# The order of two VectorE jobs in the even half steps of attention: pair maximum and waiting low part

## The diff under test

In the even half steps, VectorE does the low part (and, in half step 6, the output sum) that is left from the half step before ahead of the pair maximum; it did it behind. The odd half steps keep their order.

```diff
+                def finish(slots, b, par, half, kind):
+                    for slot in slots:
+                        if slot[0] in "kq":
+                            job(b + 1, 1 - par, slot, kind, b)
+                        if slot[0] == "o":
+                            output_sum(b - 1, 1 - par, half if par == 1 else half - 1, kind, b)
+
                 def body(b, par, half, kind):
                     late = []
                     for s in range(HEADS):
                         if s % 2 == 0:
+                            finish(late, b, par, half, kind)
                             row_max(b, s)
                         else:
...
-                        for slot in late:
-                            if slot[0] in "kq":
-                                job(b + 1, 1 - par, slot, kind, b)
-                            if slot[0] == "o":
-                                output_sum(b - 1, 1 - par, half if par == 1 else half - 1, kind, b)
+                        if s % 2 == 1:
+                            finish(late, b, par, half, kind)
                         late = step_slots(s, kind != "last", kind != "first")
```

## The computation

```python
q = heads(layernorm(x) @ Wq)        # 16 heads, 64 wide
k = heads(context @ Wk)             # 361 keys
v = heads(context @ Wv)
attn = softmax(q @ k.T * scale)     # 100 x 361 per head; masked in the second attention
x = x + merge(attn @ v) @ Wo + bo
```

## Where the time went without the edit

| what | value |
|---|---|
| median of 3 runs | 3535.58 us (3535.47 to 3536.03) |
| the profiled execution | 3532.74 us, span 3530.8 us |
| mean granted TensorE clock | 0.915 |
| PE busy | 2854.7 us (81%) |
| VectorE (DVE) busy | 1967.3 us (56%) |
| ScalarE (ACT) busy | 1596.0 us (45%) |
| GpSimd (POOL) busy | 1087.2 us (31%) |

### Its profile

The page is one execution under the profiler, slowest core; times in us unless marked ns, Lnnn a source line. Parts: engine busy times, 40 slices in busy tenths (PEclk is TensorE's granted clock), DMA queues, the critical chain, the costliest instruction groups (busy, mean ns, idle before and its releaser), DMA issues. The chain is left out here.

```text
span 3530.8 us, 78984 instructions
## 1 busy us (share of the span) xinstructions
PE 2854.7 (81%) x25545; PEld 1853.3 (52%) x25546; DVE 1967.3 (56%) x5006; ACT 1596.0 (45%) x4199; POOL 1087.2 (31%) x1909
## 2 busy tenths in 40 slices
PE   6998998998998810888888768888888888889646
PEld 3655665665666510555555525555555555555412
DVE  4666666666666557222222246666666566666598
ACT  4455454454555432333333335455455455555333
POOL 3333333333333200222222134333334333333212
PEclk9999999999999955889999859999999999999875
DMA  2000000000000063000000160000000000000201
GB/s 72 16 19 13 14 18 13 16 17 13 20 13 15 5 202 117 25 25 24 25 25 25 33 203 13 16 18 13 14 18 13 14 18 13 13 16 12 67 0 38
DMA packets 80231, 111.62 MB, mean 32 GB/s; under 512 B 9067, under 2 KB 66363, under 8 KB 79627
## 3 DMA queue, kind: packets, MB, share of 16 engines
q1 hardware_dynamic: 74666, 95.48, 8.7%
q0 software_dynamic: 5472, 14.95, 1.3%
HBM read 86.54 MB, written 23.86 MB: 31 GB/s over the span
## 5 line engine op out<-in xcount | busy, mean ns | idle before, releaser
L326 POOL TENSOR_SCALAR att_probs<-att_probs,att_rinv 100x361 f32<-100x361 f32 x1024 | 577.0, 576 | 1343.2 <-DVE att_rinv L532 1340.1
L538 DVE COPY att_pt<-att_ptps 128x300 f32<-128x300 f32 x1024 | 433.1, 464 | 335.6 <-PE att_ptps L697 334.5
L432 ACT ACTIVATE att_probs<-att_masked,att_negmax 100x361 f32<-100x361 f32 x512 | 301.5, 590 | 467.4 <-DVE att_negmax L524 467.4
L432 ACT ACTIVATE att_probs<-att_score,att_negmax 100x361 f32<-100x361 f32 x512 | 283.1, 558 | 393.5 <-DVE att_negmax L527 393.5
L524 DVE CUSTOM_DVE_ANT_0 att_masked<-att_score,att_maskb 100x361 f32<-100x361 f32 x512 | 252.7, 532 | 244.7 <-PE att_score L688 241.7
L715 PE MATMUL att_av<-att_pt,att_v 128*64 128x100 f32 (+1 forms) x6144 | 379.0, 258 | 3.0 <-DVE att_pt L538 2.8
L527 DVE TENSOR_REDUCE att_negmax<-att_score 100x2 f32<-100x722 f32 x256 | 231.8, 905 | 227.4 <-PE att_score L688 227.3
L648 PE MATMUL att_ring<-att_c_hi,att_wkv_hi 128*128 128x361 f16 x512 | 170.0, 332 | 230.4 <-DVE att_k_lo L508 205.6
L697 PE MATMUL att_ptps<-att_ident,att_probs 100*128 100x100 f32 x3072 | 352.8, 250 | 3.3 <-POOL att_probs L326 2.8
L715 PEld LDWEIGHTS att_av<-att_pt,att_v 128*64 128x64 f32 (+1 forms) x6144 | 278.5, 137 | 142.4 <-issue 136.6
L697 PEld LDWEIGHTS att_ptps<-att_ident,att_probs 100*128 100x128 f32 x3072 | 310.2, 141 | 54.5 <-POOL att_probs L326 6.2
(11 more groups left out here) (280 smaller groups left out, 6774.2 us busy)
## 6 DMA issues: line engine op xcount, KB each, us to landing
route_w_stage<-in_moe_w SPq DMA_DIRECT2D x64, 316.0 KB, 3.3
att_c_main<-in_ctx_main SPq DMA_DIRECT2D x64, 180.5 KB, 2.6
att_c_rem<-in_ctx_rem SPq DMA_DIRECT2D x64, 180.5 KB, 2.7
rows<-att_out SPq DMA_DIRECT2D x64, 100.0 KB
sum_y<-moe_y SPq DMA_DIRECT2D x10, 640.0 KB, 9.6
att_x<-in_x SPq DMA_DIRECT2D x32, 100.0 KB
route_x<-rows SPq DMA_DIRECT2D x5, 640.0 KB, 5.4
moe_xn<-route_xn SPq DMA_DIRECT2D x5, 640.0 KB, 3.8
```

Of the source, the lines that this page charges most:

```text
L326: nc.gpsimd.tensor_scalar(probs[:, h % 4, 0:KEYS], probs[:, h % 4, 0:KEYS], rinv[:, h:h + 1], 1.0, ALU.mult, ALU.mult).then_inc(norm_done, 1)
L432: nc.scalar.activation(probs[:, h % 4, 0:KEYS], src, ACT.Exp, scale=sign, bias=negmax[:, h:h + 1], accum_out=rowsum[:, h:h + 1]).then_inc( ...
L538: nc.vector.tensor_copy(pt_sb[:, h % PT_RING, :], pt_ps[h % 2][:, 0:KEY_TILES * SEQ]).then_inc(pt_done, 1)
```

## A guess before measuring

TensorE was taken to run nearly without gaps except waits at k projections; 0.91 - 0.5, about 0.4 to 0.5 us per body, gave about 27 us over two attentions of 31 bodies: 3509 us, 8 in 10 between 3475 and 3542 us.

## Timing with the edit

Change in run time: +0.9%.

The changed kernel takes 3568.62 us (3566.72 to 3571.05, 4 runs), before 3535.52 us: ratio 1.009, 95% interval 1.0075 to 1.0105, so 33.1 us slower, where the forecast was 27 us faster. The profiled execution has a span of 3566.4 us at a mean granted clock of 0.886 (before 3530.8 us and 0.915).

What follows compares the result with a forecast made beforehand.

Steps and rivals of the forecast that it cites:

- Which waits go: In the attentions, the low part first removes TensorE's waits before k3 and k6: 0.61 + 0.91 = 1.52 us per body.
- What is lost again: Half steps 2 and 4: maximum 0.52 us later, gain before k3 lost before k4, k5 starts some 0.5 us later.
- The sum at an unchanged clock: Over two attentions of 31 bodies: 0.91 - 0.5, about 0.4 to 0.5 us per body, about 27 us gained.
- The step that failed: the clock: At k5 and the output projection: the 27 us gain included no term for more falls of TensorE's clock.
- The rival: Remaining waits bunch before k4 and k5, clock falls in more bodies: 1 us per body, about 3565 us; slower: 0.17.

## Review

### Why the prediction was wrong

The main cause of the slower time: TensorE's clock falls to its lower level, 1.2 GHz, at k5 and the output projection in 22 and 30 of 30 bodies (first and second attention), where it fell in 10 and 5 before. With 24 matmuls that nothing reads put ahead of k5, where TensorE waits, the clock fell there in none of these bodies. VectorE's order was left alone and k5 started no earlier, and the changed kernel took 3475.4 us instead of 3568.6 us.

Point by point:

- **Which waits go: right.** The prediction said that TensorE's waits for low parts before k3 and k6 vanish. They did; from the scores of half step 6 to k6 it is 1.27 us in both attentions, before 2.23 and 2.39 us. So did a wait that it does not name, before the transposed x (0.31 and 0.79 us on average before).
- **What is lost again: right in kind.** It said that half steps 2 and 4 delay their maximum by the length of a low part, that the gain before k3 is lost in the wait before k4, and that k5 starts some 0.5 us later. It starts 0.51 and 0.29 us later. In the first attention the wait before k4 hardly grew (0.41 to 0.47 us on average); most of the delay shows as a wait that the prediction had not named: the scores of half step 4 for the exponentials, with 34.0 us before all scores of the first attention, where it was 5.6 us.
- **The sum at an unchanged clock: right.** It said 0.4 to 0.5 us a body and 27 us in all. With the same filler ahead of k5 in both kernels, so that k5 and the output projection run at full clock in both, the exchange is worth 31.7 us (3475.4 against 3507.1 us). The changed kernel still has 16 falls between k4 and k5 there, in the second attention, and the other has none, so 31.7 us is if anything too little.
- **The step that failed: the clock.** The sum took k5 and the output projection at the speed of before. From the start of k5 to the scores of half step 6 it took 0.63 us a body more in the first attention and 1.86 us in the second, 31 x 2.49 = 77 us, against about 40 us gained by the waits. That is a loss of 37 us; the two attentions grew by 38.4 us in the profiled execution, and the medians differ by 33.1 us. The trace before had shown the clock falling in a third of the bodies of the first attention. This stretch took 3.99 us there on average and takes 3.49 us at full clock, so a fall cost about (3.99 - 3.49) x 30 / 10 = 1.5 us. In the second attention of the changed kernel, with a fall in every body, it cost 5.63 - 3.49 = 2.14 us. A term that is already there, and that costs more in one fall than the change gains in a body, belonged in the sum.
- **The rival was named, and its reason holds in part.** The prediction gave about 3565 us for the case that the waits that are left bunch before k4 and k5 and the clock falls in more bodies (its own 1 us a body, added to 3509 us for 62 bodies, would be 3571 us), and it gave a slower kernel a chance of 0.17. In the second attention, where most of the loss lies, the reason fits. There the wait before k4 grew from 0.51 to 1.41 us and that before k5 from 1.26 to 1.85 us on average, and the clock fell in 29 or 30 of 30 bodies in each of three kernels with such waits, though their bodies differ in length: the changed kernel, the one with the exchange in half steps 2 and 4 alone, and the changed kernel with 0.70 us of matmuls added to each body. In the first attention it does not fit: with the exchange in half steps 2 and 4 alone TensorE had the changed kernel's waits ahead of k5, but 5 falls instead of 22.
- **Bunching isn't needed for more falls.** With the exchange in half steps 6, 8 and 10 alone every wait ahead of k5 stayed as before, TensorE had only less idle time behind it, and the clock fell in 26 and 23 bodies; the kernel took 3528.4 us, 8 us faster where about 65 us of waits had gone. When 1.09 us of matmuls were added to each of those bodies, at a place without idle time, the falls went back to 9 and 9, and the kernel took 3534.3 us: most of 68 us of added work was free. It is not that more TensorE work keeps the clock up: with the exchange in half steps 6, 8 and 10 alone TensorE had less idle time than before, and the clock fell in more bodies.

So, with waits like those of before and in the first attention, how often a lull ends in a fall hangs on the length of the body, and the change altered that length. The Trainium skill, "TensorE: Matmul & The Clock Gate", section "Part 1: The HAM clock gate", says that the chip watches TensorE's activity on a schedule of its own that does not start with the kernel; the two kernels with longer bodies (falls from 26 to 9 and from 22 to 13 in the first attention) agree that the same lull falls well or badly by its timing.

What stays open: in the second attention the long waits before k4 and k5 and the falls in nearly every body go together, and filling the wait before k5 took the falls behind it away; but no run kept these waits and had few falls, or had these waits without the exchange in half steps 2 and 4. That the long waits bring the falls there at any length of the body is argued from three lengths and not shown. Nor do the runs tell why a body of one length falls and a body of another doesn't.

### What to carry to other kernels

Where the trace shows TensorE's clock falling at a recurring lull, count the falls per body before forecasting a change that moves waits: here the change gained half a microsecond a body, and one fall cost 1.5 us or more. Both a longer lull and another length of the body can change their number; with every wait ahead of the lull unchanged it went from 10 to 26 of 30 bodies here. Settle such a case with filler matmuls in the lull, where TensorE waits anyway: here they made the unchanged kernel 29 us faster and the changed one 93 us faster, and only with them in both did the change show its own worth. A gain that is measured without looking at the clock may be a matter of timing rather than of the change.

### What the runs showed of the hardware

- Added TensorE work can be almost free: 68 us of matmuls at a place where TensorE never waits cost 5.9 us, as the clock fell in fewer bodies.
- TensorE was granted the lower clock in bodies in which no lull was longer than 2.23 us and in which it was otherwise nearly always busy: over 1195 us of the second attention the changed kernel kept it busy for 1085 us, and had a mean granted clock of 0.92 against 0.99 before. A lull of the same length did not always bring it: with 1.26 us on average before k5 in both, the clock fell in 10 of 30 bodies of the first attention before and in 26 with the exchange in half steps 6, 8 and 10 alone.
- VectorE now stands 171.3 us in all waiting for the output projection, in 64 bodies, ahead of the maximum of half step 6. That cost no time that the trace shows: k6 follows the scores after 1.27 us in either attention.
